# A four-layer MoE, attention and 4-bit FFN kernel: the last layer's weight work moves from GpSimd to VectorE and ScalarE, and biases and LoRA factors load early

## Chip, cores and metric

One Trainium2 chip, all 8 cores. Each core takes 128 of the 1024 rows of x, and its own copy of the weights; the cores do not talk to each other. The metric is the device time in microseconds of the slowest core, as a median of runs.

## The reference, cut

```python
x = x + L0_xattn(layernorm(x), token_ids, ctx, ctx, ctx)   # 4 experts by token id: silu(h Wg) * (h Wu) Wd, Wg = Wu = Wd = ctx
x = x + L0_ffn(layernorm(x), ...)                          # 64 experts, top 8 by a router, F = 64, and a shared expert
x = x + L1_xattn(layernorm(x), ctx)                        # 8 heads of 16 channels per core, keys = values = ctx
x = x + L1_ffn(layernorm(x), ...)

def L1_ffn(x1, ...):
    w_up = ((w_up_q - 7.5) * repeat(w_up_scale, 64, axis=1)).T        # int32 in [0, 16)
    x2 = relu(x1 @ w_up + b_up + x1 @ w_up_lora_a @ w_up_lora_b)
    w_down = ((w_down_q - 7.5) * repeat(w_down_scale, 64, axis=1)).T
    return x2 @ w_down + b_down + x2 @ w_down_lora_a @ w_down_lora_b
```

D = 256, the last layer's H = 1024, LoRA rank 16.

## The kernel before

It is written engine by engine: each of the five blocks (SyncE, GpSimd, TensorE, ScalarE, VectorE) is one program in a fixed order, and semaphores join them. An engine runs its list in order, so one wait holds all that stands behind it. In the names of the profile, POOL is GpSimd, DVE VectorE, ACT ScalarE, PE TensorE, SP SyncE.

Most matmuls take fp32 numbers as two fp16 parts: a high part (ScalarE, a rounded copy) and a low part (number minus high part, VectorE or GpSimd), in three passes high x high, low x high, high x low.

**Expert stage** (about 22 to 70 us). The 64 experts lie in 8 groups; the gate and up weights of group g (1 MB) go to one of three slots of `gst`, the down weights (512 KB) to `wd`. SP issues group g when VectorE has taken the low parts out of the slot (`gu_lo`; for g = 3, when GpSimd has, `first_lo`). There are nine chunks c: silu on ScalarE (line 698), the routing weight (875) and the product `pr` (882) on VectorE, transposes, a copy `pT` on ScalarE (705), and the down matmuls (466). The last chunk's product ends the stage with the residual add (892).

**Normalising** is `moments` (773 to 775) on VectorE, a power on GpSimd (`deviation`, 260), and `normalise` (780) on VectorE. GpSimd runs it in its own order: `deviation(2)` is for the attention's norm, `deviation(3)` for the last layer's.

**Attention** (about 87 to 104 us). The normalised rows are split in two fp16 parts (899, 901), stacked by TensorE, copied by ScalarE (732); then for each of 8 heads scores on TensorE (523), a maximum (908) and a shift (910) on VectorE, exponentials on ScalarE (743), transposes on TensorE (536) and their copy in turns on ScalarE (736) and VectorE (904). TensorE is kept busy by `hold_clock`, 12 matmuls ahead of the attention and 8 ahead of the last layer (365).

**The last layer's weights.** `upw` and `dnw` are 128x2048 each: the 4-bit numbers lie there as int32 and are turned into floats in place. GpSimd's `dequantise` does that in two ops (321: minus 7.5 times 16; 323: times the scales `ups`, or `dns` in `ctxT`'s room); ScalarE writes the high part (726 for up, 752 for down) over the scales, GpSimd's `low` the low part (328). GpSimd's order after line 332: dequantise up, LoRA factors A (`ast` to `aw`, 336 to 339), bias (`bst` to `bup`, 342 to 344), `deviation(2)`, dequantise down, low up, `deviation(3)`, low down. The LoRA factors B lie in `bs`, which is the last slot of `gst`, so their load waits for the experts (line 229 on); ScalarE writes their high part `bw` (728), VectorE the low part (920) after attention. The biases are the last loads of all (236, 237). TensorE needs all of it only from line 573 on.

## Time and profile before

| | |
|---|---|
| median of 2 runs | 126.01 us (125.97 to 126.04) |
| the profiled execution | 126.31 us, span of its slowest core 124.5 us |
| spans of cores 0 to 7 | 118.9, 122.8, 124.5, 123.1, 118.0, 121.7, 124.5, 124.1 us |
| busy on core 2 | PE 87.7, DVE 78.3, PE weight loads 58.1, ACT 54.4, POOL 44.5 us |
| DMA | 19.41 MB, mean 156 GB/s, nearly all before 74 us |

A span runs from a core's first to its last instruction. Busy shares are means over stages that have different limits, so the table says little of what a change is worth; the order of the rows in time does. "[3.0 <-PE ps L466]" behind a row means that the engine was idle for 3.0 us before it and that line 466 on TensorE ended most of that. Matmul rows merge neighbours ("x8"), and their ends are modelled.

### The profile page before, as it was taken

What the parts mean: (1) busy time and instruction counts of PE and PEld (TensorE: products, weight loads), DVE (VectorE), ACT (ScalarE), POOL (GpSimd) and SP (SyncE); (2) the same over time, 40 slices, a digit from 0 to 9 for tenths busy, and PEclk for the clock granted to TensorE, in tenths of its full rate; (3) what the DMA queues carried; (4) which work ended last, traced back from release to release, by engine and by line L of the source; (5) the groups of instructions that cost most, each with busy time, mean ns of one, the idle gap of its engine ahead of it and who ended that gap; (6) DMA issues with size and microseconds to landing.
All of it is one profiled execution on the core that took longest, in us unless ns stands there. A gap on an engine that the chain in (4) does not pass through costs nothing.

```text
span 124.5 us, 1481 instructions; the slowest of 8 cores (118.0 to 124.5 us)
## 1 busy us (share of the span) xinstructions
PE 87.7 (70%) x524; PEld 58.1 (47%) x524; DVE 78.3 (63%) x113; ACT 54.4 (44%) x104; POOL 44.5 (36%) x53
## 2 busy tenths in 40 slices
PE   0229990799999999799962980020979989139991
PEld 0029870244577586467842520010445654019990
DVE  2727277957999859493397304999467869861231
ACT  4253596459581854851351900000597784010310
POOL 3619958960000000003289319999000000940000
PEclk9999999559999999999999589755555599965799
DMA  3799999799979999999999800000000000000001
GB/s 71 212 296 322 358 321 341 245 346 362 230 250 354 309 330 293 333 178 221 244 223 148 165 27 3 0 0 0 0 0 5 0 0 0 0 0 5 0 0 42
DMA packets 6527, 19.41 MB, mean 156 GB/s; under 512 B 724, under 2 KB 3864, under 8 KB 5240
## 3 DMA queue, kind: packets, MB, share of 16 engines
q1 hardware_dynamic: 6376, 19.32, 54.2%
q8 instruction: 4, 0.07, 0.2%
q14 instruction: 3, 0.02, 0.1%
q10 hardware_dynamic: 144, 0.00, 0.1%
HBM read 19.19 MB, written 0.13 MB: 155 GB/s over the span
## 4 chain that ended last, share of the span: by engine, by line
DMA 21%; issue 19%; PE 17%; SPq 14%; POOL 13%; DVE 11%; ACT 3%; POOLq 0%; DVEq 0%; ACTq 0%
DMA bdn<-bdn_in 10%; SPq L236 7%; DMA gst<-gu_in 6%; DVE h L780 5%; SPq L211 5%; DMA ctxT<-ctxT_in 5%; PE ps L446 4%; PE ps L585 4%; DVE gu L796 4%; POOL dnw L323 4%; POOL ups L328 3%; PE ps L390 3%; POOL gu L270 2%; POOL dnw L321 2%; POOL rs L260 1%
## 5 line engine op out<-in xcount | busy, mean ns | idle before, releaser
L446 PE MATMUL ps<-gu,hT 128*128 128x512 f16 (+1 forms) x108 | 24.4, 379 | 0.5 <-ACT hT L667 0.5
L647 ACT ACTIVATE gu<-gst 128x1024 f16<-128x1024 f32 x16 | 16.8, 1053 | 8.7 <-DMA gst<-gu_in 8.6
L796 DVE SCALAR_TENSOR_TENSOR gu<-gst,gu 128x1024 f16<-128x1024 f32 x14 | 16.6, 1218 | 0.0
L446 PEld LDWEIGHTS ps<-gu,hT 128*128 128x128 f16 x108 | 10.7, 102 | 11.4 <-issue 2.6
L466 PE MATMUL ps<-wd,work 128*128 128x256 f32 x64 | 15.8, 393 | 0.0
L321 POOL TENSOR_SCALAR upw<-upw 128x2048 f32<-128x2048 int32 x1 | 1.9, 1897 | 31.1 <-DMA upw<-upq_in 31.1
L780 DVE TENSOR_SCALAR h<-x,mv,rs 128x256 f32<-128x256 f32 x4 | 8.9, 2236 | 6.2 <-POOL rs L260 6.2
L466 PEld LDWEIGHTS ps<-wd,work 128*128 128x128 f32 x64 | 11.8, 195 | 1.3
L882 DVE TENSOR_TENSOR work<-work 128x512 f32<-128x512 f32 (+1 forms) x9 | 10.5, 1164 | 3.0 <-ACT work L698 1.9
L402 PE MATMUL ps<-qs,sel 128*128 128x256 f16 x16 | 3.1, 344 | 12.2 <-DVE qs L899 9.0
L371 PE MATMUL ps<-id,h 128*128 128x128 f32 x6 | 2.0, 444 | 13.1 <-DVE h L780 13.1
L260 POOL TENSOR_TENSOR rs<-rs,power 128x1 f32<-128x1 f32 x4 | 2.3, 582 | 22.8 <-DVE rs L775 22.8
L875 DVE TENSOR_TENSOR work<-ps,comb 128x512 f32<-128x512 f32 (+1 forms) x9 | 5.7, 628 | 5.0 <-PE ps L446 5.0
L732 ACT ACTIVATE work<-ps 128x256 f16<-128x256 f32 x4 | 1.2, 390 | 16.3 <-PE ps L402 16.3
L536 PE MATMUL ps<-id,gu 128*128 128x128 f32 x32 | 7.6, 394 | 0.8 <-ACT gu L743 0.8
L402 PEld LDWEIGHTS ps<-qs,sel 128*128 128x128 f16 x16 | 1.6, 114 | 13.6 <-DVE qs L899 9.5
L743 ACT ACTIVATE gu<-ps,shift 128x256 f32<-128x256 f32 x16 | 7.3, 477 | 0.9 <-DVE shift L910 0.9
L705 ACT ACTIVATE work<-ps 128x512 f32<-128x512 f32 (+1 forms) x9 | 4.9, 545 | 6.2 <-PE ps L455 6.2
L455 PE MATMUL ps<-id,work 128*128 128x128 f32 x32 | 5.0, 274 | 3.4 <-DVE work L882 3.4
L371 PEld LDWEIGHTS ps<-id,h 128*128 128x128 f32 x6 | 0.9, 204 | 13.9 <-DVE h L780 8.5
L536 PEld LDWEIGHTS ps<-id,gu 128*128 128x128 f32 x32 | 5.3, 198 | 3.4 <-ACT gu L743 1.7
L698 ACT ACTIVATE work<-ps 128x512 f32<-128x512 f32 (+1 forms) x9 | 4.9, 540 | 4.3 <-PE ps L446 4.3
(142 smaller groups left out, 180.8 us busy)
## 6 DMA issues: line engine op xcount, KB each, us to landing
gst<-gu_in SPq DMA_DIRECT2D x8, 1024.0 KB, 8.8
wd<-down_in SPq DMA_DIRECT2D x8, 512.0 KB, 10.0
ctxT<-ctxT_in SPq DMA_DIRECT2D x4, 256.0 KB, 5.8
upw<-upq_in SPq DMA_DIRECT2D x1, 1024.0 KB, 16.5
ups<-ups_in SPq DMA_DIRECT2D x2, 512.0 KB, 17.4
dnw<-dnq_in SPq DMA_DIRECT2D x1, 1024.0 KB, 24.9
ctxT<-dns_in SPq DMA_DIRECT2D x2, 512.0 KB, 25.5
gst<-lora_b_in SPq DMA_DIRECT2D x1, 480.0 KB, 20.5
```

What stands on the lines that cost most here:

```text
L211: sp.dma_start(dst[QBLOCK * a:QBLOCK * (a + 1), :].rearrange("p (k n) -> p k n", k=n), src[a:a + n * 2 - 1:2, :].unsqueeze(0).broadcast_to ...
L236: sp.dma_start(bst[:, :, :], bup_d).then_inc(bias_loaded, 16)
L446: last = mm(bank(2 * a + c % 2)[:, 0:width], hT[:, r, k, :], gu[:, w, g, a, k, at:at + width], start=w + r + k == 0, stop=r == 1 and k == ...
L455: last = nc.tensor.transpose(bank(4 + c % 2)[:, P * i:P * (i + 1)], pr[:, c % 2, P * i:P * (i + 1)], id32[:, :])
L466: last = mm(bank(6)[:, 0:D], pT[:, c % 2, P * i:P * (i + 1)], wd[:, g, at // P + i, :], start=c == 0 and i == 0, stop=c == NCH - 1 and i = ...
L536: last = nc.tensor.transpose(bank(TURN_BANK[i % len(TURN_BANK)])[:, at:at + P], ex[:, i, t, P * s:P * (s + 1)], id32[:, :])
L647: run(gu[:, 0, g, a], gst[:, g % NS, a], ACT.Copy, scale=WS).then_inc(gu_hi, 1)
L743: last = run(ex[:, i, t, :], bank(SCORE_BANK[i % len(SCORE_BANK)])[:, D * t:D * (t + 1)], ACT.Exp, scale=ATT * INV, bias=shift[:, i, t:t + ...
L780: return v.tensor_scalar(h[:, :], x[:, :], mv[:, 0:1], rs[:, 1:2], ALU.subtract, ALU.mult)
L796: v.scalar_tensor_tensor(gu[:, 1, g, a], gst[:, g % NS, a], WS, gu[:, 0, g, a], ALU.mult, ALU.subtract).then_inc(gu_lo, 1)
L875: v.tensor_tensor(pw[:, c % 2, 0:w].rearrange("p (e f) -> p e f", f=F), bank(2 + c % 2)[:, 0:w].rearrange("p (e f) -> p e f", f=F), comb[: ...
L882: v.tensor_tensor(pr[:, c % 2, 0:w], pw[:, c % 2, 0:w], sil[:, c % 2, 0:w], ALU.mult).then_inc(p_ready, 1)
```

## The change

GpSimd loses `dequantise` and `low`. VectorE gets `dequantise` in one op (minus 7.5, times the scales, without the factor 16) and `weights_low` in one op (times 16, minus the high part); ScalarE's high parts take the factor 16 as their scale. The up weights are dequantised ahead of the residual add that ends the expert stage, their low part and the down weights' dequantise stand ahead of the scores, ScalarE's high part of the down weights stands in the loop over heads after head index 5, and the low part after the loop. LoRA factors B get a tile of their own, `bs`, and both LoRA loads and both bias loads are issued after group 2 of the experts, ahead of group 3.

```diff
--- before.py
+++ after.py
@@ -88,6 +88,7 @@
         bdn = sb("bdn", [P, D], F32)
         ast = sb("ast", [P, KB + HB, R], F32)
         aw = sb("aw", [P, 2, KB + HB, NPART, SLOT], F16)
+        bs = sb("bs", [NPART * SLOT, H + D], F32)
         bw = sb("bw", [NPART * SLOT, H + D], F16)
         tp = sb("tp", [NPART * SLOT, 2, P], F16)
         hT = sb("hT", [P, 2, KB, P], F16)
@@ -133,8 +134,6 @@
         rec, att = part(0, D), part(D, D)
         ex = gu[:, 1, 0:HEADS // 2, :, :, :].rearrange("p g a k n -> p (g a k n)").bitcast(F32).rearrange("p (n t s) -> p n t s", n=HEADS, t=KB)
         eT = gst[:, 0:2, :, :, :].rearrange("p a b c n -> p (a b c n)").rearrange("p (n c) -> p n c", n=HEADS)
-
-        bs = gst[0:NPART * SLOT, NS - 1, :, :, :].rearrange("p a k n -> p (a k n)")[:, 0:H + D]
 
         x2 = part(2048, H).bitcast(F16).rearrange("p (s b t) -> p s b t", s=2, b=HB)
         xo = part(3072 + D, D)
@@ -223,18 +222,17 @@
                 if g == 2:
                     sp.dma_start(sgst[:, :, :], sgu_d).then_inc(shared_loaded, 16)
                     sp.dma_start(swd[:, :], sdown_d).then_inc(shared_loaded, 16)
+                    sp.dma_start(ast[:, :, :], lora_a_d).then_inc(lora_loaded, 16)
+                    sp.dma_start(bs[:, :], lora_b_d).then_inc(lora_loaded, 16)
+                    sp.dma_start(bst[:, :, :], bup_d).then_inc(bias_loaded, 16)
+                    sp.dma_start(bdn[:, :], bdn_d.broadcast_to([P, D])).then_inc(bias_loaded, 16)
             sp.dma_start(upw[:, :].bitcast(I32), upq_d).then_inc(upq_loaded, 16)
             load_scales(ups, ups_d, KB, ups_loaded)
 
-            sp.wait_ge(gu_lo, UNITS * (NG - NG % NS - 1))
-            sp.dma_start(ast[:, :, :], lora_a_d).then_inc(lora_loaded, 16)
-            sp.dma_start(bs, lora_b_d).then_inc(lora_loaded, 16)
             sp.dma_start(dnw[:, :].bitcast(I32), dnq_d).then_inc(dnq_loaded, 16)
 
             sp.wait_ge(y0_done, NE)
             load_scales(dns, dns_d, HB, dns_loaded)
-            sp.dma_start(bst[:, :, :], bup_d).then_inc(bias_loaded, 16)
-            sp.dma_start(bdn[:, :], bdn_d.broadcast_to([P, D])).then_inc(bias_loaded, 16)
             sp.wait_ge(out_ready, 1)
             sp.dma_start(out_d, xo[:, :]).then_inc(out_stored, 16)
             sp.wait_ge(out_stored, 16)
@@ -316,22 +314,7 @@
             last.then_inc(vals_ready, 1)
 
 
-            def dequantise(w, q_loaded, scales, s_loaded, done):
-                pool.wait_ge(q_loaded, 16)
-                link(gp.tensor_scalar(w[:, :], w[:, :].bitcast(I32), -7.5, WF, ALU.add, ALU.mult))
-                pool.wait_ge(s_loaded, 16 * 2)
-                gp.tensor_tensor(w[:, :], w[:, :], scales, ALU.mult).then_inc(done, 1)
-
-            def low(w, parts, ready, hi_ready, done):
-                pool.wait_ge(ready, 1)
-                pool.wait_ge(hi_ready, 1)
-                gp.tensor_tensor(parts[:, 1].rearrange("p a n -> p (a n)"), w[:, :], parts[:, 0].rearrange("p a n -> p (a n)"),
-                                 ALU.subtract).then_inc(done, 1)
-
-
             link(gp.memset(aw[:, :, :, :, :], 0.0))
-            dequantise(upw, upq_loaded, ups[:, :], ups_loaded, up_ready)
-
             pool.wait_ge(lora_loaded, 16 * 2)
             link(gp.tensor_scalar(ast[:, :, :], ast[:, :, :], WS, 1.0, ALU.mult, ALU.mult))
             a_in = ast[:, :, :].unsqueeze(2).broadcast_to([P, KB + HB, NPART, R])
@@ -343,10 +326,7 @@
             link(gp.tensor_copy(bup[:, 0], bst[:, :, :]))
             gp.tensor_tensor(bup[:, 1], bst[:, :, :], bup[:, 0], ALU.subtract).then_inc(bup_ready, 1)
             deviation(2)
-            dequantise(dnw, dnq_loaded, dns, dns_loaded, dn_ready)
-            low(upw, upp, up_ready, up_hi, up_lo)
             deviation(3)
-            low(dnw, dnp, dn_ready, dn_hi, dn_lo)
 
         @block.tensor
         def _(pe):
@@ -716,6 +696,9 @@
                 if c == 4:
                     act.wait_ge(shared_done, 1)
                     run(shp[:, 0, :], bank(7)[:, 0:F], ACT.Silu, scale=INV).then_inc(shared_silu, 1)
+                if c == 7:
+                    act.wait_ge(lora_loaded, 16 * 2)
+                    run(bw[:, :], bs[:, :], ACT.Copy, scale=WF).then_inc(bw_hi, 1)
                 if c == 5:
                     act.wait_ge(shared_turned, 1)
                     run(pTs[:, :], bank(7)[0:F, 2 * F:2 * F + P], ACT.Copy).then_inc(shared_pT, 1)
@@ -723,9 +706,7 @@
             turned_out(NCH - 1)
 
             act.wait_ge(up_ready, 1)
-            run(upp[:, 0].rearrange("p k n -> p (k n)"), upw[:, :], ACT.Copy).then_inc(up_hi, 1)
-            act.wait_ge(lora_loaded, 16 * 2)
-            run(bw[:, :], bs, ACT.Copy, scale=WF).then_inc(bw_hi, 1)
+            run(upp[:, 0].rearrange("p k n -> p (k n)"), upw[:, :], ACT.Copy, scale=WF).then_inc(up_hi, 1)
 
             for j in range(HEADS // 2):
                 act.wait_ge(q_stacked, j + 1)
@@ -745,11 +726,13 @@
                 last.then_inc(exp_done, 1)
                 if i % 2 == 1:
                     turned_exps(i - 1)
+                if i == HEADS - 3:
+                    act.wait_ge(dn_ready, 1)
+                    run(dnp[:, 0].rearrange("p b d -> p (b d)"), dnw[:, :], ACT.Copy, scale=WF).then_inc(dn_hi, 1)
             act.wait_ge(rec_turned, 1)
             run(rec, bank(7)[:, 0:D], ACT.Copy).then_inc(rec_ready, 1)
 
             act.wait_ge(dn_ready, 1)
-            run(dnp[:, 0].rearrange("p b d -> p (b d)"), dnw[:, :], ACT.Copy).then_inc(dn_hi, 1)
             rows_high(2)
             narrow_high(0)
             for a in range(2):
@@ -819,6 +802,18 @@
                 rows = slice((NPART - 1) * SLOT, NPART * SLOT)
                 v.scalar_tensor_tensor(tp[rows, n, :], bank(5)[rows, P * n:P * (n + 1)], INV, tp[rows, n, :], ALU.mult, ALU.subtract
                                        ).then_inc(t_lo, 1)
+
+            def dequantise(w, q_loaded, scales, s_loaded, done):
+
+                dve.wait_ge(q_loaded, 16)
+                dve.wait_ge(s_loaded, 16 * 2)
+                v.scalar_tensor_tensor(w[:, :], w[:, :].bitcast(I32), -7.5, scales, ALU.add, ALU.mult).then_inc(done, 1)
+
+            def weights_low(w, parts, hi_ready, done):
+
+                dve.wait_ge(hi_ready, 1)
+                v.scalar_tensor_tensor(parts[:, 1].rearrange("p a n -> p (a n)"), w[:, :], WF, parts[:, 0].rearrange("p a n -> p (a n)"),
+                                       ALU.mult, ALU.subtract).then_inc(done, 1)
 
             v.memset(sel[:, :, :, :], 0.0).then_inc(sel_cleared, 1)
 
@@ -888,6 +883,10 @@
                     dve.wait_ge(shared_silu, 1)
                     v.scalar_tensor_tensor(shp[:, 1, :], bank(7)[:, F:2 * F], comb[:, E:E + 1], shp[:, 0, :], ALU.mult, ALU.mult
                                            ).then_inc(shared_p, 1)
+            dve.wait_ge(bw_hi, 1)
+            rows = slice(SLOT, 2 * SLOT)
+            v.scalar_tensor_tensor(bw[rows, :], bs[rows, :], WF, bw[rows, :], ALU.mult, ALU.subtract).then_inc(bw_ready, 1)
+            dequantise(upw, upq_loaded, ups[:, :], ups_loaded, up_ready)
             dve.wait_ge(down_done, NCH)
             v.tensor_tensor(x[:, :], bank(6)[:, 0:D], x[:, :], ALU.add).then_inc(x1_added, 1)
             dve.wait_ge(x1_added, 1)
@@ -899,6 +898,9 @@
             v.tensor_copy(qs[:, 0, :], h[:, :]).then_inc(q_split, 1)
             dve.wait_ge(q_split, 1)
             v.tensor_tensor(qs[:, 1, :], h[:, :], qs[:, 0, :], ALU.subtract).then_inc(q_split, 1)
+            weights_low(upw, upp, up_hi, up_lo)
+            dequantise(dnw, dnq_loaded, dns, dns_loaded, dn_ready)
+
             def turned_exps(i):
                 dve.wait_ge(e_turned, i + 1)
                 v.tensor_copy(eT[:, i, :], bank(TURN_BANK[i % len(TURN_BANK)])).then_inc(eT_out[1], 1)
@@ -915,9 +917,7 @@
             v.tensor_copy(rspread, rsum[:, :, :].unsqueeze(3).broadcast_to([P, KB, HEADS, CHN])).then_inc(rspread_ready, 1)
             turned_exps(HEADS - 1)
 
-            dve.wait_ge(bw_hi, 1)
-            rows = slice(SLOT, 2 * SLOT)
-            v.scalar_tensor_tensor(bw[rows, :], bs[rows, :], WF, bw[rows, :], ALU.mult, ALU.subtract).then_inc(bw_ready, 1)
+            weights_low(dnw, dnp, dn_hi, dn_lo)
             dve.wait_ge(rec_ready, 1)
             dve.wait_ge(av_done, 1)
             link(v.tensor_tensor(att, bank(0)[:, 0:D], rec, ALU.mult))
```

VectorE's order at the end of the expert stage and ahead of the attention, before; the last product of the experts is line 882, the residual add 892, the first score maximum 908:

```order
L882 TENSOR_TENSOR work<-work 128x256 [waits p_turned,pw_done,silu_done]
L892 TENSOR_TENSOR x<-ps,x 128x256 [waits down_done]
L773 BN_STATS stats<-x 128x6 [waits x1_added]
L774 BN_AGGR mv<-stats 128x2 [waits dve_chain]
L775 TENSOR_SCALAR rs<-mv 128x1 [waits dve_chain]
L780 TENSOR_SCALAR h<-x,mv,rs 128x256 [waits dev_ready]
L899 CAST qs<-h 128x256 [waits k_stacked,dve_chain]
L901 TENSOR_TENSOR qs<-h,qs 128x256 [waits q_split]
L908 TENSOR_REDUCE negm<-ps 128x2 [waits s_done]
L910 TENSOR_SCALAR shift<-negm 128x2 [waits dve_chain]
```

The same place in the change, from behind the last product; the residual add is line 891, the first maximum 910:

```order
L888 SCALAR_TENSOR_TENSOR bw<-bs,bw 32x1280 [waits bw_hi]
L810 SCALAR_TENSOR_TENSOR upw<-upw,ups 128x2048 [waits ups_loaded,upq_loaded]
L891 TENSOR_TENSOR x<-ps,x 128x256 [waits down_done]
L756 BN_STATS stats<-x 128x6 [waits x1_added]
L757 BN_AGGR mv<-stats 128x2 [waits dve_chain]
L758 TENSOR_SCALAR rs<-mv 128x1 [waits dve_chain]
L763 TENSOR_SCALAR h<-x,mv,rs 128x256 [waits dev_ready]
L898 CAST qs<-h 128x256 [waits k_stacked,dve_chain]
L900 TENSOR_TENSOR qs<-h,qs 128x256 [waits q_split]
L815 SCALAR_TENSOR_TENSOR ups<-upw,ups 128x2048 [waits up_hi]
L810 SCALAR_TENSOR_TENSOR dnw<-dnw,ctxT 128x2048 [waits dns_loaded,dnq_loaded]
L910 TENSOR_REDUCE negm<-ps 128x2 [waits s_done]
```

Two ops (B factors, `upw`) now stand between the product and the residual add, and two (`ups` low part, `dnw`) between the split and the first maximum.

ScalarE's order at the end of the loop over heads and behind it, before; 743 are exponentials, 736 the copies of transposed ones, 752 the down weights' high part:

```order
L743 ACTIVATE gu,sums<-ps,shift 128x256
L736 ACTIVATE gst<-ps 128x512 [waits e_turned]
L749 ACTIVATE work<-ps 128x256 [waits rec_turned]
L752 ACTIVATE ctxT<-dnw 128x2048 [waits dn_ready]
L667 ACTIVATE hT<-ps 128x256 [waits h_turned]
L637 ACTIVATE tp<-ps 96x128 [waits t_done]
```

And in the change, where they are 724, 717 and 731:

```order
L717 ACTIVATE gst<-ps 128x512 [waits e_turned]
L731 ACTIVATE ctxT<-dnw 128x2048 [waits dn_ready]
L724 ACTIVATE gu,sums<-ps,shift 128x256 [waits shift_ready]
L724 ACTIVATE gu,sums<-ps,shift 128x256
L724 ACTIVATE gu,sums<-ps,shift 128x256 [waits shift_ready]
```

The high part has moved ahead of the last two heads' exponentials.

## Rows read from the trace of the kernel before

**Rows 1.** The chain that ended last, core 2: start us, us, what
```profile
61.43 12.82 DMA bdn<-bdn_in
...
75.92 0.52 POOL rs L260
```

**Rows 2.** Timeline of core 2, experts' end: start us, us, engine line op out<-in [idle before <-releaser]
```profile
61.73 0.38 ACT L698 ACTIVATE work<-ps 128x256 f32<-128x256 f32 x1 [1.79 <-PE ps L446]
...
62.87 4.50 POOL L323 TENSOR_TENSOR upw<-upw,ups 128x2048 f32<-128x2048 f32 x1 [2.84 <-DMA ups<-ups_in]
62.90 4.75 DVE L882 TENSOR_TENSOR work<-work 128x256 f32<-128x256 f32 x1
...
70.60 0.42 DVE L892 TENSOR_TENSOR x<-ps,x 128x256 f32<-128x256 f32 x1 [2.96 <-PE ps L466]
```

**Rows 3.** The same stretch on core 7, VectorE, then POOL
```profile
62.64 0.43 DVE L882 TENSOR_TENSOR work<-work 128x256 f32<-128x256 f32 x1
66.01 0.42 DVE L892 TENSOR_TENSOR x<-ps,x 128x256 f32<-128x256 f32 x1 [2.95 <-PE ps L466]
...
63.12 4.52 POOL L323 TENSOR_TENSOR upw<-upw,ups 128x2048 f32<-128x2048 f32 x1 [2.79 <-DMA ups<-ups_in]
```

**Rows 4.** Timeline of core 2 from the variance to the first score maximum
```profile
76.47 2.09 DVE L780 TENSOR_SCALAR h<-x,mv,rs 128x256 f32<-128x256 f32 x1 [4.57 <-POOL rs L260]
...
78.49 4.49 POOL L323 TENSOR_TENSOR dnw<-dnw,ctxT 128x2048 f32<-128x2048 f32 x1
78.59 4.54 DVE L899 CAST qs<-h 128x256 f16<-128x256 f32 x1
...
83.17 4.16 DVE L901 TENSOR_TENSOR qs<-h,qs 128x256 f16<-128x256 f32 x1
...
89.00 0.69 DVE L908 TENSOR_REDUCE negm<-ps 128x2 f32<-128x512 f32 x1 [1.67 <-PE ps L523]
```

**Rows 5.** Timeline of core 2, fourth normalisation
```profile
105.47 0.15 DVE L775 TENSOR_SCALAR rs<-mv 128x1 f32<-128x1 f32 x1
...
106.33 4.05 POOL L328 TENSOR_TENSOR ctxT<-dnw,ctxT 128x2048 f16<-128x2048 f32 x1
106.40 4.13 DVE L780 TENSOR_SCALAR h<-x,mv,rs 128x256 f32<-128x256 f32 x1 [0.44 <-POOL rs L260]
```

**Rows 6.** All normalises (line 780): duration ns min/median/max
```profile
L780 DVE TENSOR_SCALAR h<-x,mv,rs x4: 515/2147/4135, 4.8 to 106.4; 128x256 f32<-128x256 f32 x4
```

**Rows 7.** Timeline of core 2: prices of the kinds of work that move
```profile
23.61 1.22 DVE L796 SCALAR_TENSOR_TENSOR gu<-gst,gu 128x1024 f16<-128x1024 f32 x1
...
68.46 1.90 ACT L726 ACTIVATE ups<-upw 128x2048 f16<-128x2048 f32 x1
...
70.26 1.26 ACT L728 ACTIVATE bw<-gst 96x1280 f16<-96x1280 f32 x1
...
102.36 1.48 DVE L920 SCALAR_TENSOR_TENSOR bw<-gst,bw 32x1280 f16<-32x1280 f32 x1
```

**Rows 8.** Timeline of core 2, ScalarE in the attention loop
```profile
95.31 0.60 ACT L736 ACTIVATE gst<-ps 128x512 f32<-128x512 f32 x1 [0.74 <-PE ps L536]
...
98.47 0.60 ACT L736 ACTIVATE gst<-ps 128x512 f32<-128x512 f32 x1 [0.74 <-PE ps L536]
```

**Rows 9.** Busy us of PE, PEld, DVE, ACT, POOL in stretches; PEclk, DMA share, GB/s
```profile
34.00:35.00 1.00, 1.00 (x9) 0.95 (x8) 1.00 (x2) 1.00 (x3) 0.00 (x0) 1.00 0.17 45
74.50:79.00 4.50, 0.00 (x0) 0.00 (x0) 2.50 (x2) 0.00 (x0) 4.18 (x6) 1.00 0.00 2
80.00:83.00 3.00, 0.00 (x0) 0.00 (x0) 3.00 (x1) 0.00 (x0) 3.00 (x2) 0.50 0.00 0
...
91.00:99.00 8.00, 8.00 (x32) 4.92 (x32) 5.48 (x13) 6.22 (x24) 0.00 (x0) 0.50 0.01 2
...
110.00:116.50 6.50, 5.43 (x47) 5.04 (x48) 1.52 (x4) 1.25 (x3) 0.38 (x1) 0.50 0.01 3
```

**Rows 10.** Timeline of core 2, TensorE
```profile
51.77 0.30 PE L479 MATMUL ps<-id,shp 128*64 128x128 f32 x1 [0.77 <-DVE shp L889]
```

## The prediction

> **What bounds the kernel now.** Read the list of all cores' spans first: cores 2 and 6 are last, the dies agree, so the page's core 2 serves. The chain that ended last [rows 1] goes in the experts' stage through weights and matmuls, but from there through something else: SP issues the last bias load only at 61.43 us, it lands at 61.43 + 12.82 = 74.25, POOL prepares the bias, and only then computes the power for the third normalisation (75.92). The chain then names POOL's weight work, which is an inference at fault: the power of the fourth normalisation waited for VectorE, not the reverse. So read the timeline of both engines instead.
>
> It shows a second thing. At 62.90 VectorE starts a 128x256 product that takes 4.75 us, and ends just after POOL's 4.50 us multiply that began at 62.87 [rows 2]. On core 7 the same product starts at 62.64, half a microsecond ahead of POOL's multiply, and takes 0.43 [rows 3]. The same happens before attention: cast 4.54 beside POOL's 4.49, with a normalise of 2.09 and a subtract of 4.16 around it [rows 4]; and at the fourth normalisation, 4.13 beside 4.05 [rows 5]. The four normalises run from 515 to 4135 ns for one shape [rows 6]. Each long one ends with the POOL instruction beside it: VectorE is held out, not slowed. The Trainium skill says so too (SBUF — State Buffer, on the port pair that VectorE and GpSimd share: an exclusive lock for a whole instruction); the trace agrees, 0.43 against 4.75 us.
>
> Hence between 62.90 and 89.00, where the first score maximum starts [rows 4], the path is VectorE waiting for POOL or for the bias; then attention, ScalarE and TensorE about evenly; then VectorE held by POOL again; then TensorE.
>
> **Part by part, core 2.**
>
> *Experts' end.* The last product falls back to 0.43 and ends at 63.32 instead of 67.65. TensorE and ScalarE then need what they need on core 7, 66.01 - 63.07 = 2.94 us [rows 3], so the expert sum is ready at 66.25. But VectorE now first does two new things, ahead of the residual add in its order: the B factors' low part, 1.48 [rows 7], and the dequantise of the up weights. No row has a VectorE op of 2048 elements. Below stands nothing, above the 4.49 of POOL's multiply [rows 4]. Two VectorE rows give the slope: 1024 elements 1.22 us, 256 elements 0.42 [rows 7, 2], so 1.04 ns each, and 2048 take about 2.29. I take that, as op kind and types are near. The Trainium skill's GPSIMD Engine Reference, section 3.1, gives 2293 ns on VectorE and 4497 on GpSimd for a tensor_tensor of 2048 fp32; the sum would be the same. The scales have landed by 62.87, where POOL's wait for them ended [rows 2]; needed only at 64.8. So: 63.32 + 1.48 + 2.29 + gaps = 67.2 for the residual add, against 70.60: **-3.4**. ScalarE's copy of the B factors moves to before its last-but-one silu, where it was idle 1.79 us, and costs 1.26 [rows 7, 2]: free, and if that cover is gone it costs at most the 1.26.
>
> *Third normalisation.* The wait for the bias goes; POOL has nothing queued. Before, from the residual add's start to the end of the second split: 70.60 to 87.33 = 16.73. After: 1.30 to the variance (76.47 - 70.60 less the 4.57 idle [rows 4]); 0.78 from there to the normalise, as at the fourth, where POOL was free [rows 5]; 0.52 for it [rows 6]; then cast and subtract at no more than 0.42 each, as the add [rows 2], with gaps 3.5 in all. **-13.2**; the splits end at 70.7.
>
> *Two new ops ahead of the scores.* Up weights' low part and down weights' dequantise, 2 x 2.29 plus gaps = 4.65, stand in front of the first maximum, which before came 1.67 us after the splits' end, 83.17 + 4.16 = 87.33 [rows 4]. **+3.0**; it starts at 75.3. Their inputs: ScalarE's high part is done at 67.25 + 1.90 [rows 7]; the down scales, queued ahead of the bias, were in by 74.25 [rows 1], and are needed at 73.0. 560 KB of LoRA factors no longer stand ahead of them, at 150 to 250 GB/s at least 2 us, so about 72. If not, up to 1.3 us more.
>
> *In the attention loop* ScalarE makes the down weights' high part, 1.90 [rows 7], before the last two heads' exponentials. It sets the end there: of the 3.16 us that a pair of heads takes (turned copies at 95.31 and 98.47 [rows 8]) it works 2.46, the 6.22 of 8.00 of [rows 9]. Nothing covers a job just behind its copy: **+1.9**. The old place, after attention, lay in an idle stretch and gives nothing back.
>
> *After attention* VectorE's 1.48 of B factors is replaced by 2.29 of down weights, in front of the attention product. **+0.8**.
>
> *Fourth normalisation*: 4.13 becomes 0.52 [rows 5, 6]. **-3.6**.
>
> *The clock.* [rows 9] has it at 1.00 while TensorE idles from 74.5 to 79, at 0.50 from 80 on, at 0.50 through the whole busy loop 91 to 99. There two heads need 3.16 us, TensorE bound: 1.0 is the full 2.4 GHz, 0.5 is 1.2. At full clock ScalarE's 2.46 us per pair would bind; over three pairs -2.1 at most. Now TensorE idles less, but still from about 72.8 (the first four score blocks, which I put at 2.1 us behind the splits) to 77.1 (the first head's exponentials end 1.8 after the maximum starts): 4.3 us. After 74.5 some 5 idle us were followed by a fall [rows 9]. I expect a fall near 76 and a rise inside the loop: **-0.8**, between 0 and -2.1. In the last stage TensorE idled through the normalise of 4.13 [rows 5], and 110 to 116.5 ran at 0.50 [rows 9]. Now that idle stretch is 4.1 - 3.6 + 0.8 = 1.3, so the stage should stay at 1.00: of 5.43 us busy half could go, some of it lies beside ScalarE and VectorE: **-2.3**, between 0 and -2.7.
>
> *Early loads.* 692 KB (80 + 480 + 4 + 128) now stand ahead of expert group 3. At 350 GB/s that is 2.0 us; the queue had room: the 45 GB/s between 34 and 35 us [rows 9] leave 0.3 MB in that microsecond alone, ahead of group 5. TensorE was next held up at 51.77, by 0.77 us [rows 10]. The issues themselves stand where SP waits for GpSimd's first low part anyway. POOL's LoRA and bias work, some 3.6 us of small ops, moves to 27 to 31 us, beside VectorE's expert work, so the blocking can bite there. A row for that doesn't exist: 0 to 2 us, taken **+0.5**.
>
> Sum: -3.4 - 13.2 + 3.0 + 1.9 + 0.8 - 3.6 - 0.8 - 2.3 + 0.5 = -17.1. The profiled execution took 126.31 (span 124.5, 1.8 around it), 0.3 above the median 126.01: 109.2 or 108.9. **109.0**.
>
> **Rivals.**
> *Clock kept everywhere*: the loop at 2.4 GHz, 1.4 less: 107.4. For it, core 2 kept 1.00 through 4.5 idle us; against it, the fall right after. 18%.
> *Clock lost everywhere*: neither -0.8 nor -2.3: 112.1. For it, the loop's 8 busy us at 0.50; against it, the eight clock-holding matmuls end some 1.3 us before the last stage. 13%.
> *Early loads and POOL's early work hurt the experts*, or scales land late under VectorE's in-order wait: 2 us more, 111.0. For it, VectorE held by small POOL ops as [rows 4] has it by large ones; against it, their shortness. 12%. The Trainium skill (SBUF — State Buffer, on who owns which port) lets whichever op starts first keep the shared pair, so it would allow it.
> *Slower*: the long ops are slow by themselves and POOL's are coincidence. Then the product ends at 67.65 as before, the add starts at 71.4, the normalise at 73.5, and with 2.09 + 4.54 + 4.16 + 4.65 the first maximum starts at 89.0, no gain; + 1.9 + 0.8 gives 129.0. It decides if cast, subtract and normalise stay above about 3 us each. Against it: 0.43 on core 7, and 515 ns. 2%.
>
> **Numbers.** My forecast 55%, its own range 107.9 to 110.3. The range 106.7 to 112.5 takes in the clock cases. About 2% is what can be told from no change: faster by more 0.97, same 0.01, slower 0.02.
>
> **What would show it.** Right: product 0.42 on all cores; dequantise and low parts near 2.3; splits end near 70.7; first maximum near 75.3 directly behind the dequantise, not behind a DMA; a 1.9 us hole before the last exponentials; normalises 0.5; clock 1.00 from the fourth one on. Wrong: VectorE waiting for scales; long VectorE ops with POOL idle; TensorE idle before 60 us.

## The result, and the profile after

| | before | change |
|---|---|---|
| median, us | 126.18 (10 runs) | 113.43 (11 runs) |
| ratio, 95% interval | | 0.9007 (0.8978 to 0.9036) |
| profiled execution, us | 126.31 | 113.45 |
| its span, us: page's core | 124.5, core 2 | 111.4, core 1 |
| spans of the eight cores, us | 118.0 to 124.5 | 107.0 to 111.4 |

In some executions the cores of one die run at a lower clock and the time is some per cent longer; every ratio here comes from the executions without that, while medians and spreads of times take in all.

The change takes 12.7 us off. The prediction said 109.0 with a range of 106.7 to 112.5: the direction is right, the size too large by 4.4, and the range doesn't hold the time. Core 2 (span 110.3) is compared first, since the prediction's sum is its own. The timeline of core 2's VectorE in the change, from the last product of the experts to the first score maximum, answers to [rows 2, 4]:

```profile
66.43 0.43 DVE L877 TENSOR_TENSOR work<-work 128x256 f32<-128x256 f32 x1
66.89 1.48 DVE L888 SCALAR_TENSOR_TENSOR bw<-bs,bw 32x1280 f16<-32x1280 f32 x1
68.40 2.29 DVE L810 SCALAR_TENSOR_TENSOR upw<-upw,ups 128x2048 f32<-128x2048 int32 x1
70.61 0.42 DVE L891 TENSOR_TENSOR x<-ps,x 128x256 f32<-128x256 f32 x1
...
72.56 0.41 DVE L763 TENSOR_SCALAR h<-x,mv,rs 128x256 f32<-128x256 f32 x1 [0.67 <-POOL rs L258]
73.01 0.29 DVE L898 CAST qs<-h 128x256 f16<-128x256 f32 x1
73.34 0.42 DVE L900 TENSOR_TENSOR qs<-h,qs 128x256 f16<-128x256 f32 x1
73.68 2.29 DVE L815 SCALAR_TENSOR_TENSOR ups<-upw,ups 128x2048 f16<-128x2048 f32 x1
75.88 2.28 DVE L810 SCALAR_TENSOR_TENSOR dnw<-dnw,ctxT 128x2048 f32<-128x2048 int32 x1
78.08 0.69 DVE L910 TENSOR_REDUCE negm<-ps 128x2 f32<-128x512 f32 x1
```

Product, normalise, cast and subtract took 4.75, 2.09, 4.54 and 4.16 us; they take 0.43, 0.41, 0.29 and 0.42, and VectorE waits for nothing but 0.67 us for POOL's power. The two dequantises and the low part take the 2.29 us that the slope gave. From the product's end to the first maximum pass 11.2 us where 21.35 passed. But the product itself, which should now end at 63.3, ends at 66.86.

Behind the loop over heads, the same timeline, which answers to [rows 5]:

```profile
93.60 2.28 DVE L815 SCALAR_TENSOR_TENSOR ctxT<-dnw,ctxT 128x2048 f16<-128x2048 f32 x1
95.80 0.42 DVE L923 TENSOR_TENSOR work<-ps,work 128x256 f32<-128x256 f32 x1
...
98.32 0.41 DVE L763 TENSOR_SCALAR h<-x,mv,rs 128x256 f32<-128x256 f32 x1 [0.44 <-POOL rs L258]
...
107.77 0.42 DVE L942 SCALAR_TENSOR_TENSOR work<-ps,work 128x256 f32<-128x256 f32 x1 [0.90 <-PE ps L606]
```

Now the steps of the sum side by side, core 2. "Predicted" is the length of before with the prediction's terms for that stretch; lengths of before are from its own timeline.

| stretch | before | predicted | change |
|---|---|---|---|
| up to the end of the experts' last product | 67.65 | 63.8 | 66.86 |
| to the residual add | 2.95 | 3.9 | 3.75 |
| to the end of the second split | 16.7 | 3.5 | 3.15 |
| to the first score maximum | 1.7 | 4.6 | 4.3 |
| to the attention product | 14.9 | 16.8 | 17.7 |
| to the fourth normalise | 2.5 | 2.5 | 2.5 |
| to the end of VectorE's last operation | 16.0 | 10.1 | 9.9 |

Six stretches add up to 41.3 us where 41.4 were forecast. The 0.1 is partly luck, as the loop is 0.9 too long and the others together 1.0 too short. The first stretch is 3.1 too long, and it carries most of the miss: core 2's span is 2.9 longer than the sum gave (124.5 - 17.1 = 107.4, measured 110.3). The rest lies outside the sum. Core 2 was last in before, and in the change core 1 is, by 1.1 us (111.4), with its product's end at 67.96 + 0.43 = 68.4; and 2.05 us lie around the span instead of 1.8.

What is late is the experts' weights. ScalarE's copies of them, first on before's page (core 2), then on the change's (core 1):

```profile
L647 ACT ACTIVATE gu<-gst 128x1024 f16<-128x1024 f32 x16 | 16.8, 1053 | 8.7 <-DMA gst<-gu_in 8.6
```

```profile
L627 ACT ACTIVATE gu<-gst 128x1024 f16<-128x1024 f32 x16 | 16.9, 1053 | 16.6 <-DMA gst<-gu_in 16.6
```

The copies cost the same, the wait for the weights has grown: on core 2 from 8.6 to 17.1 us, on core 1 from 12.5 to 16.6. Idle time of ScalarE costs nothing by itself; what counts is TensorE, which does the experts' matmuls. Core 2 between 30 and 40 us, columns as in [rows 9], before:

```profile
30.00:40.00 10.00, 10.00 (x54) 6.33 (x53) 9.39 (x12) 5.67 (x9) 0.00 (x0) 1.00 0.90 283
```

And the change, with the rows around TensorE's longest wait:

```profile
30.00:40.00 10.00, 7.98 (x40) 4.54 (x39) 7.29 (x8) 4.54 (x7) 5.01 (x6) 1.00 0.99 352
```

```profile
32.56 0.60 PE L435 MATMUL ps<-id,work 128*128 128x128 f32 x4
...
35.39 1.06 ACT L627 ACTIVATE gu<-gst 128x1024 f16<-128x1024 f32 x1 [4.25 <-DMA gst<-gu_in]
36.36 0.58 ACT L678 ACTIVATE work<-ps 128x512 f32<-128x512 f32 x1
...
37.72 0.65 PE L435 MATMUL ps<-id,work 128*128 128x128 f32 x4 [1.97 <-DVE work L877]
```

ScalarE runs its list in order. The copy of group 3 (35.39) stands there ahead of a silu (36.36) that belongs to an earlier group, whose gate and up matmuls end where the transposes of 32.56 begin; so the late group holds back work that doesn't need it, and TensorE waits for the transposes' input. No run here moves that copy, so what it alone costs is not shown. As a mean of the eight cores TensorE is idle for 0.2 us of these ten in before and for 2.4 in the change, and on four cores of the change (1, 4, 5, 7) the granted clock falls to 0.83 to 0.92 there. From 40 us to the last product it is idle for 0.4 and 0.2 us only: so the stage is bound by TensorE from there on, and what it has lost it doesn't win back. Core 2 in stretches of two us, before:

```profile
24.00:26.00 2.00, 2.00 (x13) 1.03 (x12) 1.14 (x3) 0.35 (x1) 1.94 (x6) 0.50 0.86 334
26.00:28.00 2.00, 2.00 (x7) 0.62 (x5) 1.46 (x10) 1.73 (x4) 1.08 (x1) 0.50 0.96 342
28.00:30.00 2.00, 2.00 (x11) 0.93 (x10) 1.17 (x2) 2.00 (x3) 0.00 (x0) 0.98 1.07 379
```

And the change, with stretches of the loop over heads and of the last stage behind:

```profile
24.00:26.00 2.00, 1.59 (x4) 0.59 (x5) 1.88 (x3) 0.36 (x1) 1.94 (x4) 0.50 1.00 253
26.00:28.00 2.00, 2.00 (x13) 1.05 (x12) 0.52 (x2) 0.97 (x2) 2.00 (x5) 0.50 1.05 218
28.00:30.00 2.00, 2.00 (x7) 0.66 (x5) 1.26 (x9) 1.97 (x5) 0.20 (x1) 0.51 1.02 224
...
34.00:35.00 1.00, 1.00 (x7) 0.45 (x5) 0.60 (x1) 0.00 (x0) 0.85 (x3) 1.00 1.02 373
...
74.50:78.00 3.50, 1.22 (x8) 0.44 (x8) 3.50 (x2) 0.85 (x4) 0.00 (x0) 0.97 0.00 0
78.00:80.00 2.00, 0.00 (x0) 0.00 (x0) 1.93 (x6) 0.99 (x5) 0.00 (x0) 0.50 0.00 0
80.00:84.00 4.00, 3.92 (x16) 2.40 (x16) 2.47 (x6) 3.37 (x14) 0.00 (x0) 0.50 0.00 0
84.00:92.00 8.00, 7.32 (x39) 4.01 (x38) 4.14 (x11) 6.64 (x19) 0.00 (x0) 0.50 0.01 2
100.00:106.00 6.00, 6.00 (x96) 5.75 (x94) 1.83 (x4) 1.47 (x3) 0.00 (x0) 1.00 0.01 3
```

Between 24 and 30 us the stream moves 218 to 253 GB/s with its DMA engines all busy, where it moved 334 to 379 (in the two us ahead of that it is the other way round, 334 and 216). The early loads pass there: on core 2 LoRA A lands at 28.1 us and LoRA B at 32.7, and POOL's work on them, which the prediction had at 27 to 31 us, waits for that:

```profile
32.78 1.39 POOL L319 TENSOR_SCALAR ast<-ast 128x160 f32<-128x160 f32 x1 [4.59 <-DMA bs<-lora_b_in]
```

The gap of 45 GB/s at 34 us is filled (373). And the last stage has the full clock on core 2, where 110 to 116.5 had half of it; so it has on six other cores, while on core 3 the granted clock is 0.89 and the stage takes 11.8 us instead of 9.9.

### The profile page after: what moved, and what is told of

It is laid out like the page before. It is cut to its first block, busy times and chain, and to the rows that moved or that the text cites. A ratio compares the mean times of both kernels' runs of the same rounds, so it can differ in the third digit from the quotient of the medians.

```text
span 111.4 us, 1478 instructions; the slowest of 8 cores (107.0 to 111.4 us)
## 1 busy us (share of the span) xinstructions
PE 83.2 (75%) x524; PEld 55.0 (49%) x524; DVE 68.8 (62%) x117; ACT 54.6 (49%) x104; POOL 23.5 (21%) x47
## 4 chain that ended last, share of the span: by engine, by line
PE 34%; issue 24%; DMA 22%; POOL 7%; DVE 6%; SPq 3%; ACT 2%; POOLq 1%; DVEq 0%; ACTq 0%
DMA gst<-gu_in 22%; PE ps L426 12%; PE ps L446 10%; POOL gu L268 4%; PE ps L435 3%; PE ps L565 3%; SPq L215 2%; DVE upw L810 2%; POOL work L262 2%; PE ps L337 1%; DVE bw L888 1%; PE ps L338 1%; PE ps L339 1%; POOL rs L258 1%; ACT gu L627 1%
## 5 line engine op out<-in xcount | busy, mean ns | idle before, releaser
L627 ACT ACTIVATE gu<-gst 128x1024 f16<-128x1024 f32 x16 | 16.9, 1053 | 16.6 <-DMA gst<-gu_in 16.6
L426 PE MATMUL ps<-gu,hT 128*128 128x512 f16 (+1 forms) x108 | 23.8, 373 | 0.5 <-ACT hT L647 0.5
L779 DVE SCALAR_TENSOR_TENSOR gu<-gst,gu 128x1024 f16<-128x1024 f32 x14 | 16.6, 1225 | 0.0
L446 PE MATMUL ps<-wd,work 128*128 128x256 f32 x64 | 16.5, 404 | 0.0
L258 POOL TENSOR_TENSOR rs<-rs,power 128x1 f32<-128x1 f32 x4 | 2.3, 582 | 64.3 <-DVE rs L758 64.2
L446 PEld LDWEIGHTS ps<-wd,work 128*128 128x128 f32 x64 | 12.5, 206 | 1.7
L877 DVE TENSOR_TENSOR work<-work 128x512 f32<-128x512 f32 (+1 forms) x9 | 5.7, 633 | 5.7 <-ACT work L678 4.6
L351 PE MATMUL ps<-id,h 128*128 128x128 f32 x6 | 1.5, 345 | 10.1 <-DVE h L763 10.1
L435 PEld LDWEIGHTS ps<-id,work 128*128 128x128 f32 x32 | 4.2, 148 | 5.8 <-DVE work L877 4.7
L370 PE MATMUL ps<-hT,gu 128*128 128x128 f16 x48 | 5.1, 291 | 2.1 <-DVE gu L784 1.6
L370 PEld LDWEIGHTS ps<-hT,gu 128*128 128x128 f16 x48 | 4.6, 137 | 3.1 <-DVE gu L784 1.9
L910 DVE TENSOR_REDUCE negm<-ps 128x2 f32<-128x512 f32 x8 | 5.5, 684 | 0.0
L377 PE MATMUL ps<-ctxT,work 128*128 128x256 f32 x16 | 5.1, 463 | 0.4 <-DVE work L789 0.3
## 6 DMA issues: line engine op xcount, KB each, us to landing
wd<-down_in SPq DMA_DIRECT2D x8, 512.0 KB, 13.2
dnw<-dnq_in SPq DMA_DIRECT2D x1, 1024.0 KB, 18.1
```

The costliest lines, as they stand in the source:

```text
L370: last = mm(bank(4 + e % 3)[:, P * f:P * (f + 1)], cw[w][:, k, e, P * f:P * (f + 1)], hT[:, r, k, :], start=w + r + f + k == 0, stop=r == ...
L377: last = mm(bank(e)[:, 0:D], p0[:, e, f, :], ctxT[:, f, e, :], start=f == 0, stop=f == KB - 1)
L426: last = mm(bank(2 * a + c % 2)[:, 0:width], hT[:, r, k, :], gu[:, w, g, a, k, at:at + width], start=w + r + k == 0, stop=r == 1 and k == ...
L435: last = nc.tensor.transpose(bank(4 + c % 2)[:, P * i:P * (i + 1)], pr[:, c % 2, P * i:P * (i + 1)], id32[:, :])
L446: last = mm(bank(6)[:, 0:D], pT[:, c % 2, P * i:P * (i + 1)], wd[:, g, at // P + i, :], start=c == 0 and i == 0, stop=c == NCH - 1 and i = ...
L627: run(gu[:, 0, g, a], gst[:, g % NS, a], ACT.Copy, scale=WS).then_inc(gu_hi, 1)
```

## The experiments

Each kernel is told as an edit of before, of the change or of an earlier experiment. Single cores stand some 3 to 5 us apart from the first expert group on, so stages are read as means over the eight cores of one profiled execution each: when ScalarE starts on expert group 3 (the first behind the early loads), the end of the last product, the end of the splits, the first score maximum, the attention product, and the end of VectorE's last operation.

| kernel | group 3 | product's end | splits' end | first max | attention product | last |
|---|---|---|---|---|---|---|
| before | 30.1 | 65.2 | 84.9 | 86.6 | 101.7 | 120.1 |
| change | 33.9 | 66.0 | 72.9 | 77.2 | 94.7 | 107.3 |
| loads_alone | 34.3 | 68.9 | 84.6 | 86.3 | 101.6 | 119.6 |
| engines_alone | 30.1 | 62.9 | 75.5 | 79.8 | 98.8 | 112.1 |
| pool_late | 34.0 | 66.5 | 74.7 | 79.4 | 96.9 | 109.8 |
| loads_last2 | 30.4 | 62.9 | 69.6 | 75.3 | 92.7 | 105.8 |
| bias_early | 32.1 | 64.2 | 70.4 | 74.9 | 92.7 | 105.1 |
| lora_early | 33.8 | 66.1 | 73.4 | 78.1 | 95.5 | 108.1 |
| b_early | 33.3 | 65.0 | 71.8 | 76.6 | 94.1 | 106.5 |
| bulk_early | 33.3 | 65.7 | 71.9 | 76.4 | 94.2 | 106.8 |
| dn_late | 30.0 | 62.6 | 68.8 | 73.3 | 89.1 | 102.6 |
| after_again | 34.2 | 66.4 | 73.3 | 77.6 | 95.1 | 107.7 |
| after_hold | 34.2 | 66.7 | 73.6 | 77.9 | 93.3 | 106.5 |
| best2 | 30.2 | 62.7 | 68.9 | 71.0 | 87.4 | 100.9 |

Before group 3 the kernels agree: the first copy of group 2 stands between 24.1 and 25.1 in all of them. SP issues group 3 at a mean of 22.1 us in before and in the change, so the delay doesn't lie in SP's list. And one execution is a fair measure of group 3: in the kernels with all four loads late it stands between 30.0 and 30.4, in those with all four early between 33.9 and 34.3.

**Each half alone.** `loads_alone` is before with only the loads moved (and the tile of its own that they need).

```diff
+                    sp.dma_start(ast[:, :, :], lora_a_d).then_inc(lora_loaded, 16)
+                    sp.dma_start(bs[:, :], lora_b_d).then_inc(lora_loaded, 16)
+                    sp.dma_start(bst[:, :, :], bup_d).then_inc(bias_loaded, 16)
+                    sp.dma_start(bdn[:, :], bdn_d.broadcast_to([P, D])).then_inc(bias_loaded, 16)
             sp.dma_start(upw[:, :].bitcast(I32), upq_d).then_inc(upq_loaded, 16)
             load_scales(ups, ups_d, KB, ups_loaded)
-            sp.dma_start(ast[:, :, :], lora_a_d).then_inc(lora_loaded, 16)
-            sp.dma_start(bs, lora_b_d).then_inc(lora_loaded, 16)
...
-            sp.dma_start(bst[:, :, :], bup_d).then_inc(bias_loaded, 16)
-            sp.dma_start(bdn[:, :], bdn_d.broadcast_to([P, D])).then_inc(bias_loaded, 16)
```

> The kernel before with the loads alone moved: LoRA factors B in a tile of their own, both LoRA loads and both bias loads issued ahead of expert group 3; GpSimd, VectorE and ScalarE work as before. Theory D (the early loads take the DMA queue from expert groups 3 to 7, and so delay the experts' end by about 3.5 us): ScalarE's first copy of group 3 starts near 33.5 us on most cores instead of 30.5, and the last product starts 3 to 4 us later than before; the bias wait ahead of the third normalisation (4.6 us) is gone, so about 121 to 123 us. Rival P (GpSimd's LoRA and bias work, which the change put beside the experts, holds VectorE there): in this kernel that work still stands behind the up weights' dequantise, so the experts' end stays where it was, near 63 us, and group 3 is copied near 30.5; about 120 us.

Measured 126.28 against 128.29 of before beside it, ratio 0.99 (0.9784 to 1.0016), which can't be told from no change; the expected 121 to 123 did not come. Group 3 comes at 34.3 instead of 30.1, the product 3.7 later, which answers the question in favour of the loads; the bias wait is gone, but the product's delay takes its gain, and POOL's long operations still hold VectorE.

`engines_alone` is the change with the four loads, ScalarE's high part and VectorE's low part of the B factors at their places of before.

> The change without its early loads: the four loads stand in SP's order where they stood before, the LoRA factors B are split where they were before (ScalarE behind the up weights' high part, VectorE after attention), the weight work is on VectorE and ScalarE as in the change. Both theories: the experts' last product ends near 63.3 us as in the kernel before undisturbed, but the third normalisation waits again for the bias, which lands near 74, so the first score maximum starts near 82 instead of 78 to 79.6, and 1.5 us of LoRA factors stand after attention again: 118 to 120 us. If group 3 is copied near 30.5 us here too, the delay of the experts in the change is due to its loads or to GpSimd's work on them, and not to the engines' new work.

Measured 119.24, ratio 0.9396 (0.9308 to 0.9485). Group 3 is back at 30.1, the product at 62.9: the loads delay the experts, and nothing that the engines do there. What binds instead is the bias. POOL on its core 2, where the timeline has:

```profile
74.32 0.39 POOL L325 TENSOR_SCALAR bst<-bst 4x256 f32<-4x256 f32 x1 [6.59 <-DMA bdn<-bdn_in]
74.78 0.39 POOL L326 CAST bup<-bst 4x256 f16<-4x256 f32 x1
...
75.88 0.55 POOL L258 TENSOR_TENSOR rs<-rs,power 128x1 f32<-128x1 f32 x1
```

So the halves need each other: alone the loads give nothing that is clear of noise and the engines 6%, together they give 10%.

**The loads, or POOL's early work?** `pool_late` keeps the early loads and lets POOL prepare LoRA factors and bias only behind the power of the third normalisation.

```diff
+            deviation(2)
             pool.wait_ge(lora_loaded, 16 * 2)
...
-            deviation(2)
             deviation(3)
```

> The change with GpSimd's LoRA and bias work put behind the power of the third normalisation; the loads stay early. Theory D: nothing in the experts' stage changes, the last product starts as late as in the change (66.4 to 68.0 us), total 113.4 within 0.7. Rival P: the experts' end comes back to 63 to 64 us and the time falls by about 3 us, to 110.5.

Measured 116.68, ratio 0.9237 (0.9108 to 0.9365). Neither the 113.4 nor the 110.5 came. Group 3 stays at 34.0 and the product at 66.5: POOL's small operations beside the experts have no part in the delay. Their new place costs: from the product's end to the splits' end pass 8.2 us instead of 6.9, and 4.7 instead of 4.3 from there to the first maximum. Core 2, VectorE and POOL there:

```profile
73.95 0.61 DVE L898 CAST qs<-h 128x256 f16<-128x256 f32 x1
74.60 1.28 DVE L900 TENSOR_TENSOR qs<-h,qs 128x256 f16<-128x256 f32 x1
75.80 2.48 DVE L815 SCALAR_TENSOR_TENSOR ups<-upw,ups 128x2048 f16<-128x2048 f32 x1
```

```profile
74.50 1.09 POOL L323 TENSOR_TENSOR aw<-ast,aw 128x480 f16<-128x480 f32 x1
75.68 0.45 POOL L326 TENSOR_SCALAR bst<-bst 4x256 f32<-4x256 f32 x1
76.20 2.33 POOL L327 CAST bup<-bst 4x256 f16<-4x256 f32 x1
```

**Which bytes?** `loads_last2` is `pool_late` with all four loads behind the down scales, and the B factors' parts later (ScalarE's behind the copies of the stacked queries, VectorE's in the loop over heads).

```diff
             load_scales(dns, dns_d, HB, dns_loaded)
+            sp.dma_start(ast[:, :, :], lora_a_d).then_inc(lora_loaded, 16)
+            sp.dma_start(bs[:, :], lora_b_d).then_inc(lora_loaded, 16)
+            sp.dma_start(bst[:, :, :], bup_d).then_inc(bias_loaded, 16)
+            sp.dma_start(bdn[:, :], bdn_d.broadcast_to([P, D])).then_inc(bias_loaded, 16)
```

> The change with the four loads at the very end of SP's list, GpSimd's work on them behind the power of the third normalisation, ScalarE's copy of the LoRA factors B ahead of the loop over heads and VectorE's low part of them in the loop. Theory D (the early loads delay expert group 3 by about 3.8 us, and all behind it): group 3 is copied near 30.1 us as in the kernel before (33.9 in the change), the last product ends near 63, the residual add starts near 66 (69.8 in the change), as the 1.5 us of LoRA factors no longer stand ahead of it: ratio to before 0.86 to 0.875, some 109 us where before takes 126. If the residual add stays near 69, the expert stage lost its time to something else.

`bias_early`, `lora_early` and `b_early` are `loads_last2` with, in turn, only the two bias loads (132 KB), the two LoRA loads (560 KB) and LoRA B (480 KB) ahead of group 3.

> As loads_last2, but the two bias loads (132 KB: a 4-partition one and one row broadcast to 128 partitions) early, as in the change. If bytes are the price, group 3 comes 0.7 us later than in loads_last2 (19% of 3.8), near 30.8. If the broadcast or the small packets are the price, 2 to 4 us later, near 33.

> As loads_last2, but the two LoRA loads (80 + 480 KB) early, as in the change. If bytes are the price, group 3 comes 3 us later, near 33.2, and the time is 3 us above loads_last2. If the biases' form is the price, 0.5 to 1.5 us later.

> As the kernel with all four loads last, but LoRA B (480 KB, 96 partitions of 5 KB) ahead of expert group 3. LoRA A and B together put group 3 at 33.8 us, 3.4 later than none. If B's bytes make the delay, this stays near 33.3; if the 80 KB of A in rows of 640 bytes has a share like the biases' 1.7 us, this is near 32.

`bulk_early` puts the bytes of all four there as one broad transfer of expert weights, into a tile that is overwritten later:

```diff
+                    sp.dma_start(dnw[:, 0:1384], gu_d[0].rearrange("p a k n -> p (a k n)")[:, 0:1384]).then_inc(spare, 16)
...
+            sp.wait_ge(spare, 16)
             sp.dma_start(dnw[:, :].bitcast(I32), dnq_d).then_inc(dnq_loaded, 16)
```

> As the kernel with all four loads last, but one transfer of 692 KB of expert weights, in rows of 5.5 KB over all 128 partitions, stands ahead of expert group 3 (what it brings is used by nothing). Means over the eight cores: with the four real loads there, the first copy of group 3 began at 33.9 us; with them last at 30.4. If bytes alone set the delay, this kernel pays the same as the real loads: group 3 at 33.8 or later. If the delay comes from the small rows of the LoRA A and bias loads and the 96 partitions of LoRA B, the same bytes in a broad transfer cost their 2.0 us at 350 GB/s or less: group 3 at 32.4 or earlier.

Group 3 against `loads_last2`: bias +1.7 us, LoRA B +2.9, both LoRA loads +3.4, one broad transfer of 692 KB +2.9, and the change's four loads +3.5 (3.8 against before). So neither answer is whole. The same bytes in a good shape already cost 2.9, which is 240 GB/s. The real loads' shape adds 0.6 to 0.9, from one execution of `bulk_early` and beside a scatter of 0.2 either way; the biases' 132 KB, which at 350 GB/s are 0.4, cost 1.7. The shares don't add up (1.7 and 3.4 against 3.5), so a price per load can't be read from them. About a microsecond is won back later, but the last product is still 2.8 late with the broad transfer and 3.1 with the real loads.

The times of these kernels scatter: `loads_last2` 109.76 to 117.42 us, `bias_early` 110.71 to 114.67, `lora_early` 113.72 to 121.87, so no ratio is given, and stages carry the reading; `b_early` and `bulk_early` have one run each, 112.61 and 112.7. Part of the scatter can be waits that the order brings: in `loads_last2` VectorE meets both dequantises early. Its core 7, and then its down weights:

```profile
64.02 0.43 DVE L877 TENSOR_TENSOR work<-work 128x256 f32<-128x256 f32 x1
67.75 2.29 DVE L810 SCALAR_TENSOR_TENSOR upw<-upw,ups 128x2048 f32<-128x2048 int32 x1 [3.30 <-DMA ups<-ups_in]
69.95 0.42 DVE L888 TENSOR_TENSOR x<-ps,x 128x256 f32<-128x256 f32 x1
...
79.22 2.29 DVE L810 SCALAR_TENSOR_TENSOR dnw<-dnw,ctxT 128x2048 f32<-128x2048 int32 x1 [3.84 <-DMA ctxT<-dns_in]
```

Cores 4 and 6 wait for the down scales too, 3.21 and 2.19 us, the other cores 0.64 at most; this stands in the mean first maximum of 75.3. `dn_late`, with its loads in the same order, waits 1.12 us on one core. So the late scales of the third rival occur, in some executions and on some cores, where the experts come on time; in the change VectorE waits for no scales on any core.

**The high part in the loop.** `dn_late` is `loads_last2` with both parts of the down weights behind the loop: ScalarE's after `rec`, VectorE's behind the last stage's first narrow product.

```diff
-                if i == HEADS - 3:
-                    act.wait_ge(dn_ready, 1)
-                    run(dnp[:, 0].rearrange("p b d -> p (b d)"), dnw[:, :], ACT.Copy, scale=WF).then_inc(dn_hi, 1)
...
             act.wait_ge(dn_ready, 1)
+            run(dnp[:, 0].rearrange("p b d -> p (b d)"), dnw[:, :], ACT.Copy, scale=WF).then_inc(dn_hi, 1)
             rows_high(2)
```

> As loads_last2, but the down weights' high part back behind the loop over heads on ScalarE, and VectorE's low part of them behind the last layer's first narrow product instead of ahead of the attention product. If the high part costs its whole 1.9 us in the loop and the low part its whole 2.3 us ahead of the attention product, as the prediction had it, this is 3.2 to 4.2 us faster than loads_last2, less up to 1 us that the low part now costs behind the first hidden block. If the loop hid the high part, 2 us or less.

From the first maximum to the attention product pass 15.8 us instead of 17.5 in `loads_last2`; the last stage grows from 9.9 to 11.0 on cores at full clock, since the low part now stands in it. VectorE then waits for the attention output itself, core 2:

```profile
84.17 0.69 DVE L901 COPY gst<-ps 128x512 f32<-128x512 f32 x1 [0.77 <-PE ps L516]
86.21 0.42 DVE L921 TENSOR_TENSOR work<-ps,work 128x256 f32<-128x256 f32 x1 [1.34 <-PE ps L527]
```

The two parts were priced at 1.9 + 2.3 in that stretch; 1.7 came off, as the last head's matmuls take over the end. The answer is nearer to "the loop hid it", but the run moves both parts at once and doesn't show how the 1.7 falls on them. The kernel took 112.1 (108.77 to 116.79).

**The clock.** `after_hold` is the change with 18 matmuls whose result nothing uses, behind the first four score blocks, to keep TensorE busy while it would wait for the first maximum; `after_again` is the change itself beside it.

```diff
             for i in range(len(SCORE_BANK)):
                 scores(i)
+            hold_clock(18, 0)
```

> The changed kernel itself once more, as the yardstick of the other kernels on this chip: ratio to before near 0.90.

> The change with 18 clock-holding matmuls on TensorE behind the first four score blocks, into a free bank; they compute nothing that is used. In the change TensorE stood idle there for some 4 us and the loop over heads then ran at 1.2 GHz (granted 0.5) nearly to its end. The prediction's term: at 2.4 GHz the loop is bound by ScalarE's 2.46 us per pair of heads and not by TensorE's 3.16, so the stretch from the first maximum to the attention product shortens by 1.5 to 2.1 us and granted clock stays at 1.0 in the loop. Rival: ScalarE and VectorE bind the loop anyway, under 0.5 us.

`after_again`: 113.65, ratio 0.893 (0.8702 to 0.9158). Core 2 of it, then of `after_hold`:

```profile
84.00:92.00 8.00, 6.88 (x42) 4.30 (x45) 4.45 (x10) 5.74 (x16) 0.00 (x0) 0.50 0.00 0
```

```profile
80.00:84.00 4.00, 2.95 (x19) 1.59 (x18) 3.76 (x9) 4.00 (x18) 0.00 (x0) 1.00 0.00 0
84.00:92.00 8.00, 5.69 (x48) 2.74 (x49) 5.07 (x8) 4.96 (x12) 0.00 (x0) 0.82 0.00 0
```

From the first maximum to the attention product pass 15.4 us (93.3 - 77.9) instead of 17.5, at a mean granted clock of 0.91 to 1.00 instead of 0.53 to 0.70: a gain of 2.0, close to the 2.1 that the prediction had as its bound, and 2.5 on core 2, above it. The last stage may pay for it: on cores 0, 2 and 7 the clock fell there (0.80 to 0.91), and the stage took 11.7 to 12.7 us and not 9.9; in `after_again` and in the change this stands on core 3 alone. Its executions took 111.54 to 119.18, so what the whole kernel gains is not settled.

**A better version.** `best2` joins the findings: loads last, the down weights' parts behind the loop as in `dn_late`, and VectorE's dequantise of the down weights and B factors' low part inside the loop over heads (at `i == 3` and `i == 7`), where its copies wait for TensorE anyway.

```diff
-            dequantise(dnw, dnq_loaded, dns, dns_loaded, dn_ready)
...
+                if i == 3:
+                    dequantise(dnw, dnq_loaded, dns, dns_loaded, dn_ready)
```

> A version meant to beat the change: the four loads last in SP's list, GpSimd's work on them behind the third normalisation's power, ScalarE's high part of the down weights back behind the loop, VectorE's dequantise of the down weights in the loop (after head index 3), the low part of the LoRA factors B in the loop (after index 7), the low part of the down weights behind the last layer's first narrow product. Expected from the stages of loads_last2: the first maximum comes 0.6 us after the splits instead of 4.6 with loads_last2, group 3 is on time; 104 to 107 us, ratio 0.83 to 0.85. A wait of VectorE for the down scales is no longer ahead of the scores, so the scatter of loads_last2 (109.8 to 117.4) should shrink.

Measured 110.9 (107.69 to 115.04), ratio 0.8538 (0.8213 to 0.8862). The first maximum comes 2.1 us behind the splits instead of 4.3, the attention product 7.3 us earlier than in the change. The expected 0.6 overlooked that the up weights' low part, 2.29 us, still stands ahead of the first maximum, and the scatter did not shrink. One wait is left that can feed it: ScalarE's copy of the B factors stands ahead of the loop over heads and their load is now among the last. It waited 2.78 us on core 5 of `best2` and 1.66 at most elsewhere; on core 5 the stretch from the first maximum to the attention product took 18.1 us, and 15.4 to 16.5 on the others. `best2_hold` adds nine clock-holding matmuls as above:

> best2 with 9 clock-holding matmuls behind the first four score blocks. If the clock then holds through the loop, 1 to 2 us faster than best2; if TensorE's idle time there is too short for a fall anyway, no difference.

It took 108.44 (107.24 to 112.53), ratio 0.8506 (0.8321 to 0.8691). From the product's end to the last operation pass 38.0 us against 38.2 for `best2`, so the hold matmuls showed no clear gain of their own here, though the granted clock from the first maximum to the attention product was 0.73 to 1.00 against 0.58 to 0.69. The wait for the B factors is there too, on core 7 (18.9 us for that stretch, 15.0 to 16.4 on the others):

```profile
75.78 1.27 ACT L714 ACTIVATE bw<-bs 96x1280 f16<-96x1280 f32 x1 [4.08 <-DMA bs<-lora_b_in]
```

Both ratios have their interval below the change's 0.9007 (0.8978 to 0.9036); `after_again` beside them has a wide one that overlaps with theirs, but its last operation ends at 107.7 against 100.9.

## Why the prediction was right, and where it failed

*What binds: right.* The path between 62.90 and 89.00 was VectorE held out by POOL's long operations and the bias. With these gone the four operations fell to the short durations of [rows 3] and [rows 6], and `engines_alone` and `loads_alone` show both causes apart.

*Third normalisation, -13.2, and experts' end, -3.4: right.* 16.7 us became 3.15 (3.5 forecast), and product to add 3.75 (3.9); the durations of 4.75, 2.09, 4.54 and 4.16 us are gone on every core from the experts' end on. The slope through two durations gave the 2048-element operations to the hundredth, 2.29 us; the integer input changed nothing.

*Two ops ahead of the scores, +3.0: right*, +2.6. The down scales were in time, but perhaps by help of the delay: with the experts on time `loads_last2` waited 3.84 us for them on core 7.

*Loop, +1.9 + 0.8 - 0.8: size off by 0.9 on core 2.* The copies of the transposed exponentials are 3.16 us apart as before, and the high part stands where it was forecast. The fall of the clock came where PE idled, at 78 instead of 76 since all is 2.8 later. The rise is what the prediction misread. It took before's loop as half clock throughout, from 91 to 99 [rows 9]; behind that, before's core 2 has

```profile
100.00:102.00 2.00, 1.99 (x22) 1.08 (x14) 0.93 (x4) 1.49 (x5) 0.00 (x0) 1.00 0.00 0
```

so the rise already lay inside before's loop, ahead of its last transposes. In the change it did not come on core 2 until 94 (0.50 up to there), nor on core 6. From the first maximum to the attention product the granted clock is 0.64 on core 2 in before and 0.53 in the change, 0.54 on core 6; the other six show 0.60 to 0.71, and five of them need 0.4 us less than core 2. So on core 2 the clock term was not a gain, its sign was wrong. How the 17.7 - 14.9 = 2.8 divide among the three terms is not shown; `dn_late` got back only 1.7 for the high and the low part.

*Fourth normalisation and last stage, -3.6 - 2.3: right* on core 2, -6.1 in all, at a clock of 1.00. "Clock 1.00 from the fourth one on" held on seven of eight cores.

*Early loads, +0.5 (0 to 2): this step failed.* They cost 3.1 to 3.8 us, 3.5 on core 2 (66.86 - 63.32). The step read the 45 GB/s between 34 and 35 us [rows 9] and TensorE's single wait of 0.77 [rows 10] as room that would take the bytes in. Three things were wrong with that. The rate: 350 GB/s is what good stretches show, and even a broad transfer was charged at 240. The shape: biases of 132 KB cost 1.7 us. And the room: the gap stands behind group 3, so it gives that group nothing, and TensorE's near lack of waits was not slack but the opposite. An engine that runs without a pause has no idle time in which to catch up: from group 3 to group 7 the groups follow each other by 4.8 us in before, with TensorE busy almost throughout, so group 3's delay becomes idle time of TensorE (2.2 us more between 30 and 40 us) and stays. The lateness of ScalarE's first copy is 3.8 us at group 3, 3.3 at group 4 and 5, 3.0 at group 6 and 2.8 at group 7. By SP's timeline, mean of all cores, group 5 is issued at 32.2 us in before and 32.4 in the change, group 6, which waits for the late group 3, at 35.9 and 38.7, group 7 at 41.0 and 44.1. The term's upper bound of 2.0 was the bytes at a good rate, which is nearly a lower bound.

*Core 2 as the last core: luck of the draw.* The sum took the slowest core of one execution, and in the change another one was last, by 1.1 us. With core 2 last the time would have been about 112.3 (110.3 and the 2.05 around it), still some 3 us above the forecast but inside the range.

*The rivals.* The third, early loads hurting the experts by 2 us more (111.0, 12%), is what happened, with a mechanism partly other than named: the queue, not POOL's small operations, which `pool_late` clears. Its 2 us more than the forecast's 0.5 were too few as well: it gave 111.0, and the range ended at 112.5, where the clock cases put it. The clock lost everywhere (112.1) is nearest to the measured time by number, but not by mechanism: it is out by the last stage, as the slower case is by every short product.

What stays open: how the 0.6 to 0.9 us beyond a broad transfer's price fall on row size, the 96 partitions of LoRA B and the broadcast, how much of TensorE's loss is idle time and how much the fallen clock of four cores, and how much of the scatter of `loads_last2` and its kin comes from late scales and late B factors.

## What to carry to other kernels

Here 692 KB put ahead of a weight stream that was busy throughout delayed the next group by 2.9 us even in a broad shape, and 132 KB in a poor one by 1.7. So take the bytes at the stream's rate (2.0 us) as the lower bound of such a move, and look for relief only in a gap that stands before the first consumer that matters. Then look at that consumer: if it runs without idle time to the end of the stage, what it loses once is lost for good. When an operation takes five to sixteen times its twin's duration and ends with another engine's, charge the other engine and price the moved work by the short twins; here the six stretches priced so came within 0.1 us of 41 in sum, single ones within 0.9. A freed engine meets the next load sooner: once one delay is removed, look which landing the in-order engine now waits for.

## What the runs showed of the hardware beyond that

The hold-out goes both ways. In `pool_late` VectorE's cast took 0.61 and its subtract 1.28 us beside POOL's small operations (0.29 and 0.42 alone), and POOL's cast of 4x256 took 2.33 us beside VectorE's 2.48, where it takes 0.39 by itself in `engines_alone`. This is the exclusive lock for a whole instruction that the Trainium skill describes (SBUF — State Buffer, on the port pair that VectorE and GpSimd share); the trace agrees that either engine can be the one held.

With the DMA engines' busy share between 0.86 and 1.07 in either case, core 2 moved 218 to 253 GB/s between 24 and 30 us in the change, with the LoRA and bias loads in its queue, and 334 to 379 in before: a full share does not mean full bytes. (Before has such a stretch too, 215 GB/s at a share of 0.98 from 32 to 34 us, so the early loads are not the only cause of one.) `bulk_early` moved 276 to 307 in these same stretches:

```profile
24.00:26.00 2.00, 2.00 (x7) 0.74 (x6) 1.51 (x10) 1.97 (x5) 1.85 (x3) 0.55 0.96 276
26.00:28.00 2.00, 2.00 (x11) 0.92 (x10) 1.29 (x3) 1.49 (x2) 0.00 (x0) 1.00 1.03 295
28.00:30.00 2.00, 2.00 (x13) 1.17 (x11) 2.00 (x3) 0.00 (x0) 0.00 (x0) 1.00 0.97 307
```
